# Linear attention and binary convolution: layer norm of the last two pairs inside the attention loop, float32 context, joint convolution

**Trace summary.** One profiled execution on the slowest core, in us unless ns is written; L12 is line 12 of the kernel. 1 busy time (PEld: TensorE's weight loads), 2 busy tenths in 40 slices (PEclk: granted clock), 3 DMA queues, 4 the chain that ended last, 5 costly groups with the idle time before them and its releaser, 6 DMA issues.

```text
span 115.4 us, 2123 instructions
## 1 busy us (share of the span) xinstructions
PE 86.5 (75%) x784; PEld 53.5 (46%) x790; DVE 74.9 (65%) x130; ACT 60.7 (53%) x117; POOL 14.6 (13%) x26
## 2 busy tenths in 40 slices
PE   5999998955398599999999998995999991400000
PEld 5744644622165357666766584644646441400000
DVE  4628458479788979599499969392342459267500
ACT  3055989887048573768555656545154240189100
POOL 6000537444300000000000000000000000005400
PEclk9999999999999999999999999999599999555555
DMA  3699244445323000000000000034265252007885
GB/s 71 202 324 278 46 91 94 91 91 131 87 60 79 15 0 6 0 0 0 6 0 0 0 6 0 0 78 104 51 135 128 61 124 58 0 0 177 204 205 140
DMA packets 5596, 9.07 MB, mean 79 GB/s; under 512 B 1684, under 2 KB 1748, under 8 KB 5588
## 3 DMA queue, kind: packets, MB, share of 16 engines
q1 hardware_dynamic: 4724, 8.69, 31.2%
q10 hardware_dynamic: 864, 0.26, 0.9%
HBM read 2.66 MB, written 2.10 MB: 41 GB/s over the span
## 4 chain that ended last, share of the span: by engine, by line
PE 61%; DVE 16%; ACT 12%; issue 4%; ACTq 1%
PE ps L642 8%; PE ps L629 7%; PE ps L607 5%; PE ps L630 5%; PE ps L648 4%; DVE ST L527 4%; ACT OUT L378 4%; PE ps L586 4%; PE ps L579 4%; DVE mx L474 4%; PE ps L768 4%; PE ps L669 3%; PE ps L755 3%; PE ps L703 3%; PE ps L660 3%
## 5 line engine op out<-in xcount | busy, mean ns | idle before, releaser
L311 ACT ACTIVATE E<-ps 128x512 f32<-128x512 f32 x32 | 18.1, 596 | 7.9 <-PE ps L630 7.8
L499 DVE TENSOR_TENSOR e_lo<-E 128x1024 bf16<-128x1024 f32 x16 | 19.3, 1217 | 1.4 <-ACT E L311 1.1
L474 DVE TENSOR_REDUCE mx<-ps 128x1 bf16<-128x1024 f32 x16 | 18.9, 1220 | 1.0 <-PE ps L607 1.0
L629 PE MATMUL ps<-wk_max,S 128*128 128x256 bf16 x64 | 15.3, 275 | 1.7 <-ACT wk_max L277 1.2
L630 PE MATMUL ps<-wk_lo,S 128*128 128x256 bf16 x64 | 15.2, 273 | 0.0
L246 POOL TENSOR_TENSOR OUT<-OUT,X 128x512 f32<-128x512 f32 x2 | 2.8, 1400 | 68.0 <-ACT OUT L378 68.0
L226 POOL TENSOR_SCALAR x_hi<-XN,cst 128x512 bf16<-128x512 f32 x8 | 8.7, 1093 | 18.1 <-DVE XN L452 18.1
L642 PE MATMUL ps<-E,XT 128*128 128x256 bf16 x64 | 9.4, 292 | 0.8 <-issue 0.8
L607 PE MATMUL ps<-S,wk_hi 128*128 128x512 bf16 x26 | 8.1, 380 | 2.0 <-DVE XN L452 1.7
L452 DVE TENSOR_TENSOR XN<-ps,rstd 128x512 f32<-128x512 f32 x8 | 5.5, 688 | 5.6 <-ACT rstd L266 5.5
L629 PEld LDWEIGHTS ps<-wk_max,S 128*128 128x128 bf16 x64 | 6.2, 97 | 5.4 <-ACT wk_max L277 1.4
(11 more groups left out here) (111 smaller groups left out, 135.3 us busy)
## 6 DMA issues: line engine op xcount, KB each, us to landing
X<-X SPq DMA_DIRECT2D x16, 128.0 KB, 2.3
out<-OUT SPq DMA_DIRECT2D x16, 128.0 KB, 2.4
X<-in_x SPq DMA_DIRECT2D x3, 512.0 KB, 4.5
S<-x_hi SPq DMA_DIRECT2D x8, 128.0 KB, 2.3
S<-x_lo SPq DMA_DIRECT2D x8, 128.0 KB, 2.3
X<-in_x SPq DMA_DIRECT2D x2, 256.0 KB, 3.6
wc_in<-in_L_conv_W SPq DMA_DIRECT2D x1, 288.0 KB, 8.1
w_in<-in_L_conv_w_qkv ACTq DMA_DIRECT2D x1, 192.0 KB, 3.8
```

The source lines that it names most:

```text
L311: nc.scalar.activation(E[:, b % 2, 2 * g:2 * g + 2, :].rearrange("p k j -> p (k j)"), kt_ps[g % 2], ACT.Exp).then_inc(exp_ready, 1)
L474: nc.vector.tensor_reduce(mx[:, b % 2, t:t + 1], k_ps[t], AX.X, ALU.max).then_inc(max_ready[t], 1)
L499: nc.vector.tensor_tensor(e_lo[:, b % 2, half, :].rearrange("p k j -> p (k j)"), e, e.bitcast(bf16)[:, 1::2], ALU.subtract).then_inc(elo_r ...
L629: nc.tensor.matmul(dst, chunk, wk_max[:, b % 2, :], start=True, stop=False)
```

**Old kernel.**

- time, median of 2 runs: 118.4 us (118.32 to 118.49)
- profiled execution: time, span: 117.32 us, 115.4 us
- TensorE busy: 86.5 us (75%)
- VectorE busy: 74.9 us (65%)
- ScalarE busy: 60.7 us (53%)
- GpSimd busy: 14.6 us (13%)
- mean granted TensorE clock: 0.909 of full speed

**Computes.**

```python
# attention, 8 heads of 32
xn = (x - mean_c) / sqrt(var_c + eps) * g + b
q, k, v = split(einsum('bchw,oc->bohw', xn, w_qkv))
k = softmax(k, axis=pixels)
context = einsum('bhcn,bhdn->bhcd', k, v)
out = einsum('bhcd,bhcn->bhdn', context, q * scale)
x1 = einsum('bchw,oc->bohw', out, w_out) + b_out + xn
# binary convolution, batch norm over images and pixels, residual
y = conv3x3(sign(x1), sign(W))
out = (y - mean(y)) / sqrt(var(y) + eps) * gamma + beta + x1
```

**Change tried.** Layer norm runs ahead for four units; units 4 to 7 go through it inside the loop over the images 0 to 3. The key maxima of a pair are computed from `x_hi` (64 rows of an image, no stacked input) by pixel halves. The constant rows of `S` and `XT` are written once. `XT` is float32, the sum of high and low part built in PSUM, and the context is one float32 matmul per chunk, on alternating column halves; `e_lo` is gone. `matrix` handles both images of a pair in one matmul per head group. Scaling of `R` moves from ScalarE to VectorE. The first two pairs are convolved jointly, in pieces placed between other TensorE work; the third pair by halves, without moving its residual; the statistics follow that layout. Weight preparation is reordered and partly moved into the loop.

```diff
 # TensorE: keys for the maxima
-                    last = nc.tensor.matmul(k_ps[t][:, h * BANK:(h + 1) * BANK], wk_hi[:, t * P:(t + 1) * P],
-                                            S[:, b, h * BANK:(h + 1) * BANK], start=True, stop=True)
+            def half_keys(q, h, t):
+                ...
+                for d in two:
+                    last = nc.tensor.matmul(k_ps[:, d, :], wk_hi[d * C:d * C + C, t * P:(t + 1) * P],
+                                            x_hi[d * C:d * C + C, q, h * BANK:(h + 1) * BANK], start=True, stop=True)
 # TensorE: transposed input, and context
-                        last = nc.tensor.transpose(xt_ps[n % 2][:, (2 * k + e) * P:(2 * k + e + 1) * P], ...
+                    nc.tensor.matmul(dst, x_hi[:, q, chunk], ident_bf[:], start=True, stop=False)
+                    last = nc.tensor.matmul(dst, x_lo[:, q, chunk], ident_bf[:], start=False, stop=True)
-                    nc.tensor.matmul(d_ps, XT[:, b, k].rearrange("p d c -> p (d c)"),
-                                     E[:, b % 2, k, :].bitcast(bf16)[:, 1::2], start=(k == 0), stop=False)
-                for h in two:
-                    pe.wait_ge(elo_ready, 2 * b + h + 1)
-                    for k in range(h * CPB, (h + 1) * CPB):
-                        d = k % 2
-                        last = nc.tensor.matmul(d_ps[d * C:d * C + C, :], XT[:, b, k, 0, :], e_lo[:, b % 2, k, :],
-                                                start=False, stop=(k >= CH - 2))
+                    d = k % 2
+                    last = nc.tensor.matmul(d_ps[d * C:d * C + C, :], XT[:, b, k, :], E[:, b % 2, k, :],
+                                            start=(k < 2), stop=(k >= CH - 2))
 # TensorE: matrix(q)
-                for d in two:
-                    for t in range(NT):
-                        last = nc.tensor.matmul(m_ps[:, d * C:(d + 1) * C], wq[:, d, t, :], R[:, t, d, :],
+                for t in range(NT):
+                    last = nc.tensor.matmul(m_ps, wq[:, t, :], R[:, t].rearrange("p d c -> p (d c)"),
 # TensorE: the order before and in the loop
-            for n in range(2, UNITS):
-                variance(n)
-                if n + 2 < UNITS:
-                    center(n + 2)
-                ...
+            variance(2)
+            first_keys(0, 0)
+            variance(3)
+            transpose_x(0)
+            first_keys(0, 1)
+            center(4)
+            first_row(0)
             for b in range(B):
                 keys_t(b, 0)
+                ...                               # half_keys of the next pair
+                if b < AHEAD:
+                    variance(b + AHEAD)
                 keys_t(b, 1)
+                if b > 2:
+                    project(b - 2)
                 keys_t(b, 2)
+                ...                               # half_keys, transpose_x, weights
+                if b in (5, 7):
+                    apply_matrix(b // 2 - 2)
                 keys_t(b, 3)
+                if b + 1 < AHEAD:
+                    center(b + AHEAD + 1)
+                ...
+                if b > 1:
+                    context(b - 1)
+                if b % 2 and b >= 3:
+                    matrix(b // 2 - 1)
+            convolve_first(0, 2)
             project(LAST - 1)
-            matrix(2)
             context(LAST)
             apply_matrix(2)
-            pe.wait_ge(exp_ready, B * GROUPS)
+            convolve_first(2, 4)
             project(LAST)
-            convolve(0)
+            convolve_first(4, 6)
             matrix(3)
-            convolve(1)
+            convolve_first(6, 9)
             apply_matrix(3)
-            convolve(2)
-            convolve(3)
+            convolve_third()
+            convolve_last()
 # TensorE: convolutions
+                for k in range(first, end):       # convolve_first
+                    for h in range(HALVES):
+                        for d in two:
+                            for q in two:
+                                last = nc.tensor.matmul(ps[q * C:(q + 1) * C, 2 * d + h, :], *taps(q, h, d, k),
+                                                        start=(k == 0), stop=(k == TAPS - 1))
+                for h in range(HALVES):           # convolve_third
+                    for k in range(TAPS):
+                        for d in two:
+                            last = nc.tensor.matmul(ps[d * C:(d + 1) * C, 4 + h, :], *taps(2, h, d, k),
+                                                    start=(k == 0), stop=(k == TAPS - 1))
 # VectorE: in the loop, and statistics
-            def split_lo(b, h):                   # e_lo
-                ...
+            def scale_r(b):
+                ...
+                nc.vector.tensor_tensor(R[:, :, b % 2, :], r_ps[:, :, 0:C],
+                                        rz[:].unsqueeze(2).broadcast_to([P, NT, C]), ALU.mult).then_inc(r_ready, 1)
+            def half_max(q, h, t):
+                dve.wait_ge(k_ready, 4 * q + 2 * h + t + 1)
+                nc.vector.tensor_reduce(mxp[:, h, :, t], k_ps, AX.X, ALU.max).then_inc(max_ready, 1)
-                    dve.wait_ge(conv_done, b // 2 + 1)
+                    dve.wait_ge(conv_done, 1 if j < 4 else j // 2)
 # ScalarE: after the loop
-            signs(3, 0, 1)
-            signs(3, 1, 2)
             act.wait_ge(conv_done, 1)
-            nc.scalar.copy(Y[:], c_ps[0]).then_inc(y_ready, 1)
+            nc.scalar.copy(Y[:], ps[:, 0, :]).then_inc(y_ready, 1)
+            signs(3, 0, 1)
+            signs(3, 1, 2)
```

More of the change, by code:

```diff
@@ L118, in banks, with pc, pv, xt_ps @@
             return ps[:, a:a + n, :].rearrange("p a n -> p (a n)")
-        pc = [ps[:, n, :] for n in range(PC)]
-        pv = [ps[:, 4, :], ps[:, 5, :]]
-        xt_ps = [ps[:, 6, :].bitcast(bf16), ps[:, 7, :].bitcast(bf16)]
+        def pc(n):
+            return ps[:, n if n < AHEAD else 2, :]
+        def pv(n):
+            return ps[:, 4 + n % 2 if n < AHEAD else 3, :]
+        def xt_ps(n):
+            return ps[:, 6 if n < AHEAD else 3, :]
+        k_ps = ps[:, 0:2, :]
+        kt_ps = [ps[:, 4, :], ps[:, 5, :]]
@@ L200, in _ @@
[L200 to L205, removed]
+                for d in two:
+                    sp.dma_start(X1[q * C:(q + 1) * C, 2 * d:2 * d + 2, :], X[d * C:(d + 1) * C, q, :]
+                                 ).then_inc(x1_moved[q], 16)
@@ L212, in _, with constant_rows @@
                                     pattern=[[-1, P]], channel_multiplier=1).then_inc(ident_ready, 1)
-            nc.gpsimd.memset(SG[:, :, 0:H + 2:H + 1, :], 0.0).then_inc(sg_zeroed, 1)
-            pool.wait_ge(sg_zeroed, 1)
-            nc.gpsimd.memset(SG[:, :, :, 0:W + 2:W + 1], 0.0).then_inc(sg_zeroed, 1)
+            def constant_rows(first, end, done):
+                for d in two:
+                    for row, value in ((d * C, MINUS_ONES), (C - d * C, 0.0)):
+                        if done:
+                            pool.wait_ge(s_const, done)
+                        nc.gpsimd.memset(S[row:row + 1, 2 * first + d:2 * end:2, :].bitcast(f32), value
+                                         ).then_inc(s_const, 1)
+                        done += 1
             def split_hi(n):
@@ L236, in _ @@
-            pool.wait_ge(wqv_ready, 3)
-            for d in two:
[L238 to L246, removed]
+                nc.gpsimd.tensor_copy(x_hi[:, q, part], XN[:, q, part]).then_inc(hi_ready, 1)
@@ new lines, in _ @@
+            constant_rows(0, 1, 0)
+            nc.gpsimd.memset(XT[:, :, :, 0:1], -1.0).then_inc(xt_const, 1)
+            pool.wait_ge(wkh_ready, 1)
+            for s in two:
+                nc.gpsimd.tensor_copy(wk_max[:, s, :], wk_hi[:]).then_inc(wkm_ready, 1)
+            split_hi(2)
+            split_hi(3)
+            constant_rows(1, PAIRS, 4)
+            split_hi(4)
+            nc.gpsimd.memset(SG[:, :, 0:H + 2:H + 1, :], 0.0).then_inc(sg_zeroed, 1)
+            pool.wait_ge(sg_zeroed, 1)
@@ L270, in keep_xt, with row @@
                 act.wait_ge(xt_done, n + 1)
[L271 to L278, removed]
+                src = xt_ps(n).rearrange("p (k d c) -> p k d c", d=2, c=C)
+                for d in two:
+                    last = nc.scalar.copy(XT[:, 2 * q + d, h * CPB:(h + 1) * CPB, 1:C], src[:, :, d, 1:C])
+                last.then_inc(xt_act, 1)
+            def row(b, done):
+                d = b % 2
+                act.wait_ge(row_done, done)
+                act.wait_ge(wkm_ready, d + 1)
+                nc.scalar.copy(wk_max[d * C:d * C + 1, d, :], ps[d * C:d * C + 1, 0, 0:HID]).then_inc(row_ready, 1)
             act.wait_ge(dve_const, 1)
@@ L376, in _ @@
             act.wait_ge(affine_ready, 1)
[L377 to L378 removed]
+            for j in range(B):
+                nc.scalar.activation(OUT[:, j, :], ps[:, j, :] if j else Y[:], ACT.Identity, bias=bn[:, BN_SHIFT],
                                      scale=bn[:, BN_SCALE]).then_inc(t_ready, 1)
@@ L502, in reciprocal_z, with first_max @@
-            def reciprocal_z(b):
```

(158 more changed lines are left out.)

620 lines of the change are left out of this document (302 added, 318 removed).

**Forecast.** TensorE was taken to bound the kernel where the change acts. 0.5 us less work, 4 us of idle time, 2 us from the half-speed stretch and 1.8 us of statistics made 8.3 us less: 110.1 us, range 105 to 115 us.

**Outcome.** Run time went down by 7.6%.

The changed kernel takes 108.72 us (median of 11 runs, 108.44 to 110.34) against 117.82 us for the kernel before (10 runs beside them): ratio 0.924, 95% interval 0.921 to 0.928. On another chip it took 109.45 us, ratio 0.945 (0.940 to 0.951). The gain is 9.1 us on the first chip and 6.3 us on the second. Ratios and the second gain leave out runs in a slower state: one of 110.34 us on the first chip, and on the second three of the seven runs of the kernel before (the other four have a median of 115.7 us).

A forecast was written before the change was run, and what follows sets the result against it.

The forecast's parts named there:

- the early start itself: Before the loop: starting it some 18 us earlier is not the gain, since the remaining layer norm still fills TensorE.
- float32 matmuls on two column halves overlap: Context in the loop: float32 by column halves takes 1.7 to 1.9 us an image, about 2.4 us more over eight images.
- Of the 5.1 us idle I expect 4 back.: TensorE before the loop, 28 to 44 us: 4 us of its 5.1 us idle time recovered.
- TensorE's work: Sum over keys, context, query matrix and third convolution: net 0.5 us less work on TensorE.
- the keys of six images: Keys of the maxima in the loop: two 64-row halves run at once, about 2.6 us less.
- The query matrix: Query matrix of the images: half the matmuls, saving about 2 us of TensorE work.
- The third convolution: Third convolution, with only two quadrants at once: about 1.7 us more TensorE work.
- comes from a TensorE wait that the joint convolution fills: Half-speed stretch at 80 to 85 us, granted 0.66: filling the TensorE wait behind it gives 2 us back.
- the tail: After the last convolution: statistics end 1.8 us sooner; final normalisation, addition and stores keep their length.
- the sum of 8.3 us: Whole kernel: total gain forecast from TensorE work, idle time, clock and statistics, giving 110.1 us.
- The worst case of 122 us: Float32 context without overlap, 3.4 us an image, 4 us of in-order waits, no idle won back; slower had chance 0.04.
- VectorE should not become the limit: VectorE loses the low part of the exponentials, which pays for layer norm work moved behind it.

**Why the prediction was right, and where its terms were off.**

The forecast was 110 us and faster with a chance of 0.90, on the ground that TensorE bounds the kernel and that the change recovers its idle time. The kernel took 108.7 us, from 117.8 us. The mechanism held; the sizes of its terms were off in both directions, and the nearness of the sum is in part luck.

**The main cause.** The change takes away TensorE's waits. Its idle time up to the end of the last convolution fell from 10.65 to 3.66 us, 7.0 us of the 9.0 us by which the span got shorter, while its busy time rose by 1.55 us. Layer norm of units 4 to 7 inside the loop accounts for about 4 us of this: with all layer norm put ahead of the loop again and everything else of the change kept, TensorE was idle for 7.9 us up to there. The rest of the idle time won, 1.7 us of it between 64 us and the last convolution, belongs to other parts of the change, which were not run one by one.

With all layer norm ahead the kernel took 118.95 us, 2.7% more than the kernel before (interval 1.4 to 4.0%), so without the interleaving nothing of the gain is left. But this loss of about 10 us is more than the idle time. The kernel also ran from 34 to 44 us at a granted clock of 0.50, where the kernel before and the changed kernel had 1.00. With TensorE's waits filled by unused matmuls the clock stayed at 1.00, and it took 119.54 us beside 109.45 us for the changed kernel on the same chip; those matmuls were TensorE work themselves (8.1 us of records). How much of the 10 us is idle time and how much the clock, these runs do not separate beyond the 3 to 4 us of idle time that both show.

**What the prediction had right.** It said that the early start itself is not the gain, since the layer norm work still has to pass through TensorE. The first exponential starts at 18.4 us in place of 33.6 us, 15 us earlier (the forecast had some 18), and the end came 9 us earlier. It gave the relief of VectorE no term in the sum: with the float32 context alone VectorE's busy time fell from 74.9 to 56.9 us and the time stayed (ratio 0.994, 0.987 to 1.000), though that kernel also escaped a half-speed stretch at 80 to 85 us, which gave back 1.2 us of the 1.6 us that its loop had lost. It said that float32 matmuls on two column halves overlap: the context takes 1.88 us an image, at the upper end of the forecast 1.7 to 1.9 us. One after the other its 16 records of 256 columns would take an estimated 3.4 us (two records of 512 columns take 0.86 us in the centring, so 0.215 us for 256 columns). The Trainium skill, TensorEngine Tiling (Array Packing), section When to Use Tiling, gives two-fold column tiling for a stationary operand of 64 columns; the 1.88 us of this trace, 1.8 times as fast as that estimate, agree.

**The step that was too small: "Of the 5.1 us idle I expect 4 back."** Between 28 and 44 us 4.6 of 5.1 us came back, and to the end of the last convolution 7.0 us: the sum had left out 1.7 us of waits after 64 us, which it booked under the clock alone, and small waits elsewhere.

**The step that was wrong in sign: TensorE's work.** The prediction had 0.5 us less work and 2 us less from the clock. Measured busy time is 1.55 us more. Context cost 2.5 us (8 times 0.31), where 2.4 were forecast. But two 64-row matmuls of 512 columns take 0.32 us together, not half of 0.43 us, so the keys of six images save 0.86 x 6 - 0.32 x 12 = 1.3 us and not 2.6. The query matrix takes 0.64 us a pair, 2.6 us in all where the kernel before took 3.7 us, saving 1.2 us and not 2. The third convolution with two quadrants at once takes 4.0 us and not 2.1, 1.9 us more where 1.7 were forecast. The joint convolution takes 4.5 us where two single ones took 4.2, a cost that the sum did not have. The half-speed stretch at 80 to 85 us is gone: the last context and `apply_matrix` took 4.05 us there in the kernel before, and 2.49 us at a granted clock of 1.00 once only its first convolution result was copied earlier, 1.6 us less. These terms sum to 0.6 us more; the other 1.0 us were not assigned.

**The step that was not borne out: "comes from a TensorE wait that the joint convolution fills".** The waits are filled in the changed kernel, and its clock is 1.00 there. But two near copies of the kernel before, one with the float32 context alone and one with the copy moved, have the same pauses of 0.65 us and 0.75 to 0.76 us ahead of that context, and ran behind them at 1.00. So the pauses alone do not bring the drop, what does stays open, and that the term came near (1.6 us for 2 forecast) was partly luck.

**The step that was missing: the tail.** The prediction had its length kept behind the statistics. The statistics gave 1.8 us, as forecast, but mostly by another way than the layout. With the copy of the first result moved ahead alone they started 1.2 us earlier in the kernel before, and the stretch from its last convolution to the end of the statistics shrank from 3.1 to 1.8 us; in the changed kernel it is 1.4 us. The folding matmuls behind them got 0.6 us shorter because the granted clock was 1.00 there and not 0.50, and the stores 1.2 us: the changed kernel issues 10 of them and not 16, and with 16 put back the span from first output tile to end was 13.9 us and not 12.6 us.

In the sum of 8.3 us, 3.0 us more idle time recovered and 1.8 us of tail stood against 4.05 us more TensorE work than forecast: together 9.05 us, so errors of 4.8 and 4.05 us nearly cancelled. The other half of the miss of 1.3 us is that the kernel before took 117.8 us in these runs and not 118.4 us.

The worst case of 122 us does not follow from its own terms. Context at 3.4 us an image adds about 12 us to the forecast 110.1 us, which is already 122; the 4 us of new waits and the 4 us of idle time not won back would make it 130 us.

**How close the bound was.** TensorE bounds the loop only by a small margin. With 40 matmuls left out of the changed loop (the low part of the key weights for five images), TensorE's busy time from the first context to the last convolution fell by 3.7 us, but this stretch got only 2.1 us shorter (55.57 to 53.48 us): 1.6 us became waits, nearly all for VectorE and ScalarE. The prediction's sentence that VectorE should not become the limit holds, but a further cut on TensorE meets it at once.

**What to carry to other kernels.**

Where one engine carries a preamble and a loop, count its idle time up to the end and not how early the loop starts: only the idle time that the moved work fills can be won. Undoing such a move needs the same buffers and order as the kernel had that it is compared with; with two banks for the centred units in place of four, layer norm ahead of the loop made the kernel 11% slower and not 3%. A reversal can also bring a cost that the kernel before never had, here ten microseconds at half speed, so compare idle time and granted clock by stretch and not only the time. Do not book a half-speed stretch to one wait before a near copy with the same wait has been looked at. Look at the issue queue of the last stores: if it is still issuing after the last result is ready, fewer and larger stores shorten the end.

**What the runs showed of the hardware.**

- Store issues on SyncE took about 0.63 us each at 128 KB, 16 in 10.0 us. In the changed kernel four of 256 KB took 3.05 us (0.76 us each), the next two 1.84 us (0.92 us each), and four of 128 KB behind them 3.16 us (0.79 us each). The span ended 2.1 to 2.2 us behind the last issue, with 10 stores and with 16, but 5.6 us behind the last sum with 10 and 6.9 us with 16.
- TensorE's granted clock fell from 1.00 to 0.51 at about 31 us, and stayed at 0.50 from 34 to 44 us, with all layer norm ahead of the loop, where TensorE had been busy 1.18 of the 3 us before. The kernel before had been busy 0.61 of the same 3 us and stayed at 1.00. Both levels, 0.50 and 1.00, are those that the Trainium skill, TensorE: Matmul & The Clock Gate, section What's actually happening, names (1.2 and 2.4 GHz). The busy share of these stretches did not tell which would come.
- The three folding matmuls behind the statistics took 1.46 us at a granted clock of 0.50 in the kernel before and 0.84 us at 1.00 in the changed one.
- The first full-speed keys began at 17.5 us in one profiled run of the changed kernel and at 19.0 us in another, whose first centring matmuls, which read the first input, took 3.41 us and not 2.00 us. From the start of the first context to the end of the last convolution both took 55.57 us. Single spans should be compared from a common later point.
